# One kernel of a two-layer graph network: the first layer norm and projection inside the edge-items stage, and both exits of the graph attention run by chunks of five tiles

**Profile.** The page is one execution under the profiler, slowest core; times in us unless marked ns, Lnnn a source line. Parts: engine busy times, 40 slices in busy tenths (PEclk is TensorE's granted clock), DMA queues, the critical chain, the costliest instruction groups (busy, mean ns, idle before and its releaser), DMA issues. The chain is left out here.

```text
span 3410.5 us, 50376 instructions
## 1 busy us (share of the span) xinstructions
PE 2238.4 (66%) x10992; PEld 1508.0 (44%) x10993; DVE 2105.8 (62%) x3760; ACT 1195.5 (35%) x3458; POOL 1720.7 (50%) x1802
## 2 busy tenths in 40 slices
PE   0642777864997649958665699997632767644593
PEld 0421333333555525534564577775421444434341
DVE  5285877777788523344477688888753566675121
ACT  0322333324774102224201466674102666611010
POOL 1286777752554031131554777774576777720313
PEclk9875887766999669978776799998655899976555
DMA  4465989874875148743996788885895555510444
GB/s 142 120 177 162 270 261 263 261 232 157 218 218 156 50 168 283 265 157 112 359 398 223 235 277 275 281 282 142 256 291 158 148 148 148 147 44 7 129 151 131
DMA packets 456330, 673.49 MB, mean 197 GB/s; under 512 B 66642, under 2 KB 333324, under 8 KB 455617
## 3 DMA queue, kind: packets, MB, share of 16 engines
q1 hardware_dynamic: 331323, 357.10, 33.9%
q0 software_dynamic: 87248, 263.43, 25.9%
q10 hardware_dynamic: 37606, 51.18, 4.2%
HBM read 495.11 MB, written 177.80 MB: 197 GB/s over the span
## 5 line engine op out<-in xcount | busy, mean ns | idle before, releaser
L1435 POOL DMA_INDIRECT xn<-table,src_col x572 | 588.7, 1029 | 181.6 <-issue 159.0
L1476 PE MATMUL sum_h_ps<-xn,sum_h_hot 128*128 128x261 f32 (+1 forms) x1936 | 533.1, 420 | 187.4 <-DVE xn L1490 139.7
L1476 PEld LDWEIGHTS sum_h_ps<-xn,sum_h_hot 128*128 128x128 f32 x1936 | 374.9, 204 | 338.4 <-DVE xn L1490 236.2
L1050 POOL DMA_INDIRECT arena_a<-table,src_col x264 | 269.0, 1019 | 269.7 <-issue 201.5
L909 POOL DMA_INDIRECT arena_b<-table,src_col x336 | 325.6, 969 | 119.6 <-issue 99.0
L1490 DVE TENSOR_TENSOR xn<-xn,al 128x514 f32<-128x514 f32 (+1 forms) x352 | 243.9, 693 | 161.1 <-DMA xn<-table,src_col 154.9
L1499 DVE TENSOR_TENSOR arena_a<-arena_a,sum_h_ps 128x522 f32 (+1 forms) x440 | 246.5, 560 | 62.7 <-issue 42.5
L1609 PE MATMUL sum_ps<-xn,sum_hot 128*128 128x264 f32 x880 | 245.9, 407 | 31.4 <-DVE arena_a L1632 13.1
L932 PE MATMUL score_ps_hd<-arena_a,score_hot 128*128 x1320 | 242.4, 334 | 0.0
L1592 POOL TENSOR_TENSOR xn<-xn,al 128x264 f32<-128x264 f32 x220 | 153.8, 700 | 171.7 <-DMA xn<-edge_h 169.0
L942 ACT ACTIVATE xn<-score_ps_en 128x512 f32<-128x512 f32 x220 | 131.5, 598 | 273.8 <-PE score_ps_en L928 271.2
(11 more groups left out here) (486 smaller groups left out, 4481.7 us busy)
## 6 DMA issues: line engine op xcount, KB each, us to landing
xn<-edge_h SPq DMA_DIRECT2D x220, 264.0 KB, 3.1
edge_h<-arena_b SPq DMA_DIRECT2D x84, 528.0 KB, 4.4
arena_b<-kept SPq DMA_DIRECT2D x66, 516.0 KB, 5.3
xn_t<-edge_rows SPq DMA_DIRECT2D x110, 256.0 KB, 4.6
score_h_hot<-hots SPq DMA_DIRECT2D x220, 128.0 KB, 13.3
kept<-arena_a ACTq DMA_DIRECT2D x40, 516.0 KB, 8.9
xn<-kept SPq DMA_DIRECT2D x66, 257.0 KB
arena_a<-in_f_w SPq DMA_DIRECT2D x16, 1024.0 KB, 9.1
```

The lines of the kernel that those rows point to most:

```text
L1050: pool.indirect_dma_start(rows[:, q, s, :], None, table, bass.IndirectOffsetOnAxis(ap=K.src_col[:, w * SUB + s:w * SUB + s + 1], axis=0)). ...
L1435: pool.indirect_dma_start(rows[w][:, s, 0:RW], None, table, bass.IndirectOffsetOnAxis(ap=K.src_col[:, w * SUB + s:w * SUB + s + 1], axis=0 ...
L1476: ins = pe.matmul(ps[:, u, b, 0:part], lhsT=hot[:, w % QH, s, :], rhs=rows[w][:, s, b * part:(b + 1) * part], start=(s == 0), stop=(s == S ...
```

**Old kernel.**

| | us |
|---|---|
| measured, median of 3 | 3417.38 (3416.07 to 3418.66) |
| profiled execution: its time, its span | 3412.11, 3410.5 |
| busy in the span: TensorE, VectorE, ScalarE, GpSimd | 2238.4, 2105.8, 1195.5, 1720.7 |
| first VectorE instruction of `edge_items` | 16.12 |
| first statistic of the first `layer_norm` | 84.72 |
| first VectorE instruction of `finish_l0`, of `finish_l1` | 1090.85, 3016.02 |
| first copy of the logits in `route_l0`, in `route_l1` | 1183.07, 3121.92 |

**Computes.**

```python
xn = _layernorm(x, axis=-1)
x = x + _L0_gnn_ref(xn, ...) + _L0_mix_ref(xn[None], ...)[0]
x = x + _L0_ffn_ref(_layernorm(x, axis=-1)[None], ...)[0]     # 8 experts, a softmax gate
xn = _layernorm(x, axis=-1)
x = x + _L1_gnn_ref(xn, ...) + _L1_mix_ref(xn[None], ...)[0]
x = x + _L1_ffn_ref(_layernorm(x, axis=-1)[None], ...)[0]     # 32 experts
```

**Change tried.** Three places change.

1. `edge_items`, the first `layer_norm` and `project_l0` become one stage, `items_project_l0`. VectorE computes the statistics after it has written the gather's offsets; ScalarE normalises (`x * rstd + shift`) and evicts, tile by tile, while TensorE transposes and projects. The comparison `passed` moves behind the statistics and its reduction behind the edge keys. The ten stores of the edge attributes move from ScalarE's DMA queue to SyncE's.
2. In the first layer the linear attention's output product (`mix`) and both biases move out of `finish_l0` into the segment softmax, where TensorE multiplies, ScalarE evicts and GpSimd adds into `K.x`. What is left of `finish_l0`, the layer norm and `route_l0` become one stage that works by chunks of five tiles.
3. `finish_l1`, the last layer norm and `route_l1` become one stage by chunks of five tiles; GpSimd adds the biases and multiplies the own rows, VectorE does the rest.

```diff
+def chunk_moments(dve, step, K, T, c, s_var):
+    part = slice(c * U, (c + 1) * U)
+    for t in range(c * U, (c + 1) * U):
+        ins = dve.bn_stats(stats[:, t, :], K.x[:, t, :])
...
+    dve.scalar_tensor_tensor(T["var"][:, part], T["gap2"][:, part], 0.25, T["within2"][:, part], ALU.mult, ALU.add).then_inc(s_var, 1)
+
+def chunk_invert(dve, step, T, c, s_std, s_rstd):
+    dve.wait_ge(s_std, c + 1)
+    step(dve.reciprocal(T["rstd"][:, part], T["std"][:, part]))
+    dve.scalar_tensor_tensor(T["shift"][:, part], T["mean"][:, part], -1.0, T["rstd"][:, part], ALU.mult, ALU.mult).then_inc(s_rstd, 1)
+
+def chunk_norm(act, K, T, c, s_var, s_std, s_rstd, s_xn):
+    act.wait_ge(s_var, c + 1)
+    act.activation(T["std"][:, part], T["var"][:, part], ACT.Sqrt, bias=K.eps[:, 0:1]).then_inc(s_std, 1)
+    act.wait_ge(s_rstd, c + 1)
+    for t in range(c * U, (c + 1) * U):
+        act.activation(K.xn[:, t, :], K.x[:, t, :], ACT.Identity, scale=T["rstd"][:, t:t + 1], bias=T["shift"][:, t:t + 1]).then_inc(s_xn, 1)
...
 # items_project_l0, VectorE, behind the gather's offsets
-            step(dve.tensor_reduce(t_f[:, :], passed[:, :, :], AX, ALU.add))
-            step(dve.tensor_copy(K.window[:, :], t_f[:, :]))
+            dve.wait_ge(s_w, 16 * 3)
...
+            dve.wait_ge(s_x, 32)
+            for c in range(NT // U):
+                chunk_moments(dve, step, K, T, c, s_var)
+            for c in range(NT // U):
+                chunk_invert(dve, step, T, c, s_std, s_rstd)
+            step(dve.tensor_tensor(passed[:, :, :], w_row[:, :].unsqueeze(2).broadcast_to([P, W, NT - 1]),
+                                   key_t[:, :].unsqueeze(1).broadcast_to([P, W, NT - 1]), ALU.is_gt))
             dve.wait_ge(s_gather, 16 * 5 * WC)
...
 # ScalarE
+            for t in range(NT):
+                if t + 2 < NT:
+                    norm(t + 2)
+                act.wait_ge(s_across, t + 1)
+                act.activation(K.xn_t[:, :, t * P:(t + 1) * P], ps_x[:, t % 2, 0:D]..., ACT.Copy).then_inc(s_xt, 1)
+                if t >= 1:
+                    out(t - 1)
...
 # segment_softmax of layer 0: GpSimd, then TensorE
+                for c in range(NT // U):
+                    pool.tensor_tensor(K.x[:, t, :], K.x[:, t, :], bias[:, 0, :].unsqueeze(1).broadcast_to([P, U, D]), ALU.add).then_inc(s_biased, 1)
+                for c in range(NT // U):
+                    pool.wait_ge(s_biased, c + 1)
+                    pool.wait_ge(s_mixed, (c + 1) * U)
+                    for k in range(2):
+                        pool.tensor_tensor(x_view[:, k, t, :], x_view[:, k, t, :], mix_out[:, k, t, :], ALU.add)
...
+                if mixed:
+                    mix(*((0, 6), (6, 17))[d])
...
 # finish_route_l0, VectorE
+            for c in range(chunks):
+                step(dve.tensor_tensor(part, part, rden[:, t, :].unsqueeze(3).broadcast_to([P, U, H0, DH0]), ALU.mult))
+                dve.tensor_tensor(xc, xc, part, ALU.add).then_inc(s_joined, 1)
+                dve.wait_ge(s_joined, c + 1)
+                chunk_moments(dve, step, K, T, c, s_var)
+                chunk_invert(dve, step, T, c, s_std, s_rstd)
...
 # finish_route_l1, GpSimd, then VectorE
+            for c in range(chunks):
+                pool.tensor_tensor(K.x[:, t, :], K.x[:, t, :], bias[:, 0, :].unsqueeze(1).broadcast_to([P, U, D]), ALU.add).then_inc(s_biased, 1)
+                if c == 0:
+                    pool.wait_ge(s_weights, 1)
+                pool.tensor_tensor(own, own, f2[:, t, :].broadcast_to([P, U, D]), ALU.mult).then_inc(s_own, 1)
...
+            for c in range(chunks):
+                step(dve.tensor_tensor(rows, rows, f1[:, t, :].broadcast_to([P, U, D]), ALU.mult))
+                dve.wait_ge(s_biased, c + 1)
+                step(dve.tensor_tensor(xc, xc, rows, ALU.add))
+                for j in range(c * U, (c + 1) * U):
+                    dve.wait_ge(s_mm, j + 1)
+                    dve.tensor_tensor(K.x[:, j, :], K.x[:, j, :], ps_mix[:, j % 4, 0:D], ALU.add).then_inc(s_add, 1)
+                dve.wait_ge(s_own, c + 1)
+                dve.wait_ge(s_add, (c + 1) * U)
+                step(dve.tensor_tensor(xc, xc, K.tab2[:, t, 0:D], ALU.add))
+                chunk_moments(dve, step, K, T, c, s_var)
+                chunk_invert(dve, step, T, c, s_std, s_rstd)
```

More of the change, by code:

```diff
@@ L150, in __call__, with load_rows, norm_tiles, items_project_l0 @@
         self.engine.wait_ge(self.sem, self.n)
-def edge_items(prog, K, x, dst):
+def load_rows(sp, sem, dst, rows):
+    return sp.dma_start(dst, rows.partition_broadcast(P).rearrange("p a d -> p (a d)")).then_inc(sem, 16)
+def norm_tiles(st):
+    T = {"stats": st.sbuf("ln_stats", [P, NT, 6])}
+    for n in ("total", "gap", "within", "mean", "gap2", "within2", "var", "std", "rstd", "shift"):
+        T[n] = st.sbuf("ln_" + n, [P, NT])
+    return T
+def chunk_moments(dve, step, K, T, c, s_var):
+    part = slice(c * U, (c + 1) * U)
+    stats = T["stats"]
+    for t in range(c * U, (c + 1) * U):
+        ins = dve.bn_stats(stats[:, t, :], K.x[:, t, :])
+    step(ins)
+    dve.tensor_tensor(T["total"][:, part], stats[:, part, 1], stats[:, part, 4], ALU.add)
+    dve.tensor_tensor(T["gap"][:, part], stats[:, part, 1], stats[:, part, 4], ALU.subtract)
+    step(dve.tensor_tensor(T["within"][:, part], stats[:, part, 2], stats[:, part, 5], ALU.add))
+    dve.tensor_scalar(T["mean"][:, part], T["total"][:, part], 0.5, None, ALU.mult)
+    dve.tensor_tensor(T["gap2"][:, part], T["gap"][:, part], T["gap"][:, part], ALU.mult)
+    step(dve.tensor_scalar(T["within2"][:, part], T["within"][:, part], 1.0 / D, None, ALU.mult))
+    dve.scalar_tensor_tensor(T["var"][:, part], T["gap2"][:, part], 0.25, T["within2"][:, part], ALU.mult, ALU.add).then_inc(s_var, 1)
+def chunk_invert(dve, step, T, c, s_std, s_rstd):
+    part = slice(c * U, (c + 1) * U)
+    dve.wait_ge(s_std, c + 1)
+    step(dve.reciprocal(T["rstd"][:, part], T["std"][:, part]))
+    dve.scalar_tensor_tensor(T["shift"][:, part], T["mean"][:, part], -1.0, T["rstd"][:, part], ALU.mult, ALU.mult).then_inc(s_rstd, 1)
+def chunk_norm(act, K, T, c, s_var, s_std, s_rstd, s_xn):
+    part = slice(c * U, (c + 1) * U)
+    act.wait_ge(s_var, c + 1)
[3 more added lines that the diff above has]
+        act.activation(K.xn[:, t, :], K.x[:, t, :], ACT.Identity, scale=T["rstd"][:, t:t + 1], bias=T["shift"][:, t:t + 1]).then_inc(s_xn, 1)
+def items_project_l0(prog, K, A):
     with Stage(prog, "items") as st:
@@ L197, in edge_items @@
         pen_tail = st.sbuf("pen_tail", [P, (WSP - WS) + 1], BF16)
+        xn = K.xn[:, :, :].rearrange("p t d -> p (t d)")[:, 11 * WC * EB:11 * WC * EB + XR * D].rearrange("p (r d) -> p r d", r=XR)
         guard = st.sbuf("guard", [1, 1])
         zeros = K.arena_a[:, W * (NT - 1):W * (NT - 1) + E0 * CAP * D // P // 4]
-        ps_total = st.psum("ps_total", [P, NT - 1])
-        ps_turn = st.psum("ps_turn", [P, 4, WP])
+        ps_edge = st.psum("ps_edge", [P, 3, 512])
+        ps_total = ps_edge[:, 0, 4 * WP:4 * WP + NT - 1]
+        ps_turn = ps_edge[:, :, 0:4 * WP].rearrange("p r (c n) -> p r c n", n=WP)
+        ps_x = st.psum("ps_x", [P, 2, 512])
+        ps_h = st.psum("ps_h", [P, HR, 512])
+        s_w, s_mul, s_wa, s_var, s_std, s_rstd = (st.sem(n) for n in ("w", "mul", "wa", "var", "std", "rstd"))
+        s_xn, s_across, s_xt, s_h, s_hout, s_adout, s_one, s_table = (
+            st.sem(n) for n in ("xn", "across", "xt", "h", "hout", "adout", "one", "table"))
         s_const = st.sem("const")
@@ L252, in _ @@
             sp.dma_start(K.pen[WSP * P:WSP * P + 1].unsqueeze(0), pen_tail[0:1, WSP - WS:]).then_inc(s_store, 16)
+            sp.wait_ge(s_parts, 6)
+            for k in range(ENC_ROWS // 3):
+                sp.dma_start(K.attr_parts[k].rearrange("(c p e) -> p c e", c=WC, p=WP), attr_parts[:, :, k, :]).then_inc(s_stored, 16)
+            sp.wait_ge(s_one, 1)
+            for c in range(NT // U):
+                t = slice(c * U, (c + 1) * U)
+                out = K.table0[c * U * P:(c + 1) * U * P, :].rearrange("(t p) r -> p t r", p=P)
+                sp.wait_ge(s_adout, (c + 1) * U)
+                sp.dma_start(out[:, :, ROW0:ROW0 + H0], K.att_n[:, t, 0:H0]).then_inc(s_table, 16)
+                sp.wait_ge(s_hout, (c + 1) * U)
+                sp.dma_start(out[:, :, 0:ROW0], K.tab0[:, t, :]).then_inc(s_table, 16)
@@ L253, in _, with out @@
+            sp.wait_ge(s_stored, 16 * (ENC_ROWS // 3))
             sp.wait_ge(s_store, 16 * 9)
             sp.wait_ge(s_x, 32)
+            sp.wait_ge(s_table, 16 * 2 * (NT // U))
         @block.scalar
         def _(act):
[L258 to L261, removed]
+            def out(t):
+                act.wait_ge(s_h, t + 1)
+                act.activation(K.att_n[:, t, :], ps_h[:, t % HR, D:D + 2 * H0], ACT.Copy).then_inc(s_adout, 1)
+                act.activation(K.tab0[:, t, :].rearrange("p (h r) -> p h r", r=R)[:, :, 0:DH0],
```

(155 more changed lines are left out.)

234 lines of the change are left out of this document (60 added, 174 removed).

**Outcome.** Change in run time: -2.4%.

| | before | after |
|---|---|---|
| measured, median of 8 runs each, us | 3411.33 (3399.18 to 3418.66) | 3328.01 (3321.74 to 3338.15) |
| ratio | | 0.9759, 95% interval 0.9741 to 0.9777 |
| profiled execution: its time, its span, us | 3412.11, 3410.5 | 3340.12, 3338.6 |
| busy: TensorE, VectorE, ScalarE, GpSimd, us | 2238.4, 2105.8, 1195.5, 1720.7 | 2240.2, 2101.7, 1244.4, 1817.8 |

The account below looks back on a forecast made before the run. The prediction took no engine as saturated where the change acts: stages run one behind the other, VectorE and TensorE waiting in turn. Terms 31 + 47 + 39 - 4 = 113 us saved gave 3305 us, range 3280 to 3336 us.

Parts of the forecast that it names:

- first place: Layer norm and projection inside the edge-items stage: ScalarE's tile work ends near 107 us, last store near 111; 31 us saved.
- first layer's exit: Layer 0's exit in chunks of about 6.7 us on VectorE, logits' products beneath; logits near 1136 us, 47 us saved.
- What the softmax pays: Segment softmax of layer 0: GpSimd's additions need about 34 us; 4 us charged for its tail and contention with VectorE.
- Last exit: Second layer's exit: TensorE's mix, transposes and logits, about 2.2 us a tile, limit; logits near 3083 us, 39 us saved.
- The way to no gain that the forecast named: GpSimd slows VectorE in softmax and last exit, first stage stays as long: about 3425 us; slower 0.02.

**Why the prediction was right, and which terms were mis-sized.**

The time went down by 83 us, to 3328 us, and lies near the upper end of the forecast range (3280 to 3336 us); 113 us had been forecast. The direction and the mechanism of the gain were right. Of the four terms one held, one was too small, and two were wrong in the same way. That the time stayed inside the range, by 8 us, is partly luck: the first place gave 7.5 us more than forecast.

**Main cause of the gain.** Stages that ran one behind the other now run beneath one another. Layer norm and projection of layer 0 went beneath the edge items: the next stage begins at 122.9 us in place of 161.4. This part alone, on the kernel before, made it 43 us faster (ratio 0.9876). The first layer's exit reaches its logits 44.8 us after its start in place of 92.2; against that stand 17.3 us by which the softmax, which took over some of its work, became longer.

**First place, forecast 31 us, measured 38.5.** The mechanism (the layer norm and the projection run inside the edge-items stage, paced by ScalarE) was right, the size too small. ScalarE was estimated at 1.6 us a tile, without a row for it; it needed 36 us for 25 tiles, 1.44 us each. x was taken to land at 45 us; the statistics ran at 38.5 us without a wait. The edge chain was expected to slip by 10 to 15 us and slipped by 4, since the statistics fill 9 us in which VectorE had waited for the gather and a reduction of 5.65 us moved behind its start.

**First layer's exit, forecast 47 us, measured 47.4.** Chunks of 6.4 to 7.1 us on VectorE (forecast 6.7) with TensorE's work beneath them came out as summed. With one chunk in place of five the logits came 57.4 us after the start: 12.6 us are the chunks' own share. Most of the rest is the work that moved out, as VectorE's rows in the kernel before show:

```profile
1094.75 0.43 DVE L1697 TENSOR_TENSOR fin_bias<-fin_bias 128x256 f32<-128x256 f32 x1 [2.12 <-DMA fin_bias<-in_m_bo]
...
1102.07 6.83 DVE L1699 TENSOR_TENSOR x<-x,fin_bias 128x6400 f32<-128x6400 f32 x1
...
1115.79 1.42 DVE L1704 TENSOR_TENSOR x<-x,fin_ps 128x256 f32<-128x256 f32 x4
...
1136.23 0.42 DVE L1704 TENSOR_TENSOR x<-x,fin_ps 128x256 f32<-128x256 f32 x1 [0.44 <-PE fin_ps L1682]
```

The sum of the biases with its wait (2.6 us), their addition (6.8 us) and the 25 additions of the linear attention's product (20.9 us) stood one behind the other on VectorE, together 30 us. By this estimate 4 to 5 us are left for the two stage ends that were saved.

**What the softmax pays, forecast 4 us, measured 17.3.** This is the first mis-sized term. The forecast priced GpSimd's additions by GpSimd's own time (34 us, inside a stage of 57) and charged 4 us for GpSimd's tail and for contention. But in these stretches VectorE's steps waited for whole GpSimd operations. In the softmax two groups of eight scans of 16 elements took 10.24 and 5.01 us where 0.86 us a group is their own time, and the stage grew from 56.9 to 74.2 us. With GpSimd's additions left out it took 56.6 us, although TensorE's products and ScalarE's evictions stayed in it: the whole 17 us are GpSimd holding up VectorE.

**Last exit, forecast 39 us, measured 12.5 to the logits.** This is the second and larger one. The forecast took TensorE, at 2.2 us a tile, as the limit, and did not count GpSimd's bias and scaling at all. In the first chunk VectorE's steps on five columns took up to 2.85 us in place of 0.16, and the logits came 93.4 us after the start. Without GpSimd's additions they came after 72.8 us: 20.6 us of the missing 26.5 are GpSimd's, the wait for its first bias included. The first transpose on TensorE shows where most of it was lost, first in the changed kernel and then without the additions:

```profile
2988.68 0.47 PE L2543 MATMUL route_ps_x<-ident,xn 128*128 128x128 f32 x1 [15.01 <-ACT xn L193]
...
2946.50 0.48 PE L2533 MATMUL route_ps_x<-ident,xn 128*128 128x128 f32 x1 [4.45 <-ACT xn L193]
```

It came 32.4 us after the start of the exit, and 15.9 us without the additions: 16.5 of the 20.6 us are lost in the first chunk. From there to the logits the run without additions took 56.9 us, or 2.27 us a tile, so the forecast's 2.2 us a tile nearly held. Of the other 6 us some 4 are then the start, for which the forecast's own figures leave 12 us (67 to the logits, less 55 for 25 tiles); this is read from the rows and was not tried apart.

The 2.27 us a tile are a mixture of two speeds. TensorE's rows in one chunk of the changed kernel:

```profile
3001.23 0.48 PE L2543 MATMUL route_ps_x<-ident,xn 128*128 128x128 f32 x1 [2.84 <-ACT xn L193]
...
3001.71 1.92 PE L2527 MATMUL route_ps_c<-mix,xn_t 128*128 128x256 f32 x4
...
3004.60 1.91 PE L2527 MATMUL route_ps_c<-mix,xn_t 128*128 128x256 f32 x4
...
3007.48 1.06 PE L2527 MATMUL route_ps_c<-mix,xn_t 128*128 128x256 f32 x4
```

After an idle time of 2.84 us the same four products take 1.9 us for the first two tiles and 1.06 us for the third; the granted clock from 2998 to 3012 us was 0.76, between its two levels of 1.2 and 2.4 GHz. VectorE waits 1.96 and 1.61 us for products in this chunk.

**The way to no gain that the forecast named.** It was that GpSimd's additions slow VectorE throughout the softmax and the last exit, and that the first stage takes as long as before (about 3425 us, slower at 0.02). The first half came true in large part: leaving the additions out made the kernel some 38 us faster. The second did not: the first place saved 38.5 us.

**How the contention works.** A small VectorE operation with two SBUF inputs that meets a running GpSimd operation waits until that one ends: it ended at 2977.77 us, beside 2977.74 us. It isn't a matter of how many columns GpSimd moves: with the same columns in operations of one tile instead of five, the longest small step fell from 2.85 to 0.69 us, which is the length of the shorter operation, and the kernel took 3324.85 us (ratio 0.9712, against 0.9759). The statistics and the additions from PSUM, which have one SBUF input, were not slowed; `tensor_scalar`, which has one too, was (2.25 and 2.85 us). The Trainium skill's page "SBUF — State Buffer", section "Who interferes with whom", says that a VectorE instruction with two SBUF inputs contends with a GpSimd instruction that reads SBUF, and calls the pair of ports that they share "an exclusive lock"; the trace agrees (2.85 us for an operation of 0.16 us). It lets one-input VectorE instructions pass unless they run in a two-port mode, and names `tensor_scalar` among those that can; the trace agrees (1.73 us for five statistics with and without GpSimd, 2.25 us for a `tensor_scalar` of 0.17 us).

**Sum.** 38.5 + 47.4 + 12.5 - 17.3 = 81 us, beside 83 us between the medians. The forecast was 113 us; the two terms that left out or underpriced GpSimd's hold on VectorE came out 13 and 26.5 us worse than forecast, the first place 7.5 us better. These terms come from one profiled execution of each kernel, whose spans differ by 71.9 us, so that they meet the 83 us within 2 us is partly chance.

**What to carry to other kernels.**

When work is moved to an engine that stands idle, price what it does to its neighbour too: on these two engines a chain of many tiny VectorE steps beside long GpSimd operations paid one GpSimd operation per step or two, while a long VectorE operation paid at most about one (a scan of 7.62 us became 8.56, an addition of 1.49 us became 3.52). It is then GpSimd that waits: an addition of 2.9 us took up to 10.2 us in the softmax. What follows, of which only the short operations were tried (16 us faster): put long GpSimd operations beside one-input work or beside VectorE's waits, and short ones beside its chains of small steps. Before fusing stages, read the idle time ahead of the first instruction behind the seam (27.00 us before the logits in the first exit, 8.56 us after the change) and look for work of another engine to put beneath it.

**What the runs showed that was not expected.**

- The hold-up goes both ways. A GpSimd addition of 256 columns that needs 0.716 us took up to 8.0 us behind a VectorE scan that needs 7.68 us, so that GpSimd, not VectorE, ended the softmax when its work was cut into tiles (72.6 us; VectorE was done after 57.2).
- Not every small step waits: among steps that took 2.85 and 2.25 us there are two of 0.15 us, both at the moment when one GpSimd operation ends and the next begins. So eight scans cost less than eight waits: 10.24 us beside additions of 2.9 us, 5.01 us beside additions of 1.56 us, and 5.37 us beside additions of 0.72 us, that is some 3.5, 3 and 7.5 additions.
- In the first layer's exit TensorE stayed at a granted clock of 0.50, its level of 1.2 GHz, through transposes and logits, in five chunks as in one (with one chunk it was busy for 30.1 of 32 us). Four products of 8 columns for the logits took 0.86 us there; in the last exit four of 32 columns took 0.90 us at the lower level and 0.53 us where the clock had risen.
